# A Mamba layer and a gated feed-forward on one core: one small activation group moved three places earlier in ScalarE's written order

## The chip, the cores and the metric

One core of a Trainium2 chip runs the whole program. The metric is the device time of one execution in microseconds. Three executions of the kernel before took 948.22, 945.62 and 947.51 us, so the median is 947.51 us.

## The reference, cut to what matters

The input is a batch of 4 sequences of 2048 tokens with 256 channels, in 32-bit floats. Two residual layers follow one another:

```
x = x + mamba(layernorm(x))      # layernorm 1 ahead of it, layernorm 2 inside it, at its end
x = x + rwkv_ffn(layernorm(x))   # layernorm 3 ahead of it

# mamba
xz = x_in @ W_in;  x, z = xz[..., :256], xz[..., 256:]
proj = x @ W_x                                  # 256 + 16 + 16 columns
delta = softplus(proj[..., :256] @ W_dt + b_dt)
dA = exp(delta * A)                             # for each of 16 states
h_t = dA_t * h_(t-1) + (delta * x)_t * B_t      # a scan over the 2048 tokens, for each channel and state
y = sum over the states of h_t * C_t, + x * D
res = (y * silu(z)) @ W_out + x_in
res = (res - mean) * rsqrt(var + eps) * ln_g + ln_b

# rwkv_ffn, with x_prev the token before
r = sigmoid(mix_r(x, x_prev) @ W_r.T);  k = mix_k(x, x_prev) @ W_k.T
out = r * (square(relu(k)) @ W_v.T)
```

The three layer norms each need 1 / sqrt(var + eps). The kernel computes it on ScalarE as Exp(-0.5 * Ln(var + eps)).

## The kernel before, in words

Tokens are cut into 16 chunks of 512 (4 chunks to a sequence). The program is a chain of steps t = -1 to 15, written out by hand for each engine. Step t runs the scan of chunk t and, between its pieces, the projections for chunk t + 1, the output product of chunk t - 1, the feed-forward of chunk t - 2, and the statistics of layer norm 1 for chunk t + 2. All this is in the order in which each engine's own queue is written. Nothing is reordered at run time, and engines meet only at semaphores.

A step has 16 columns n = 0 to 15, one for each state of the scan. For column n and each half h of the channels:

- ScalarE writes exp(delta * A) of 128x512 elements into one of three PSUM banks (`exps`, L726, tile da_ps).
- VectorE runs the scan over it (L1114). It reads da_ps and dbx. In the 9 columns of `SPLITS` it leaves the result in the bank and then multiplies it by C itself (L1130 by halves, L1121 whole). In the 7 others the scan writes to hg in SBUF and GpSimd multiplies by C (L615).
- GpSimd makes dbx = u * B for two columns at a time (L600), up to six columns ahead.
- TensorE adds hg up over the states in PSUM (L1400), one or two columns behind.

Three banks for 32 halves means that ScalarE can run at most one and a half columns ahead of the scans. Where a chunk is not the last of its sequence, ScalarE also copies the last element of every column to `carry` (L737 for split columns, L732 for the others), and such a copy stands in its queue ahead of the next exp.

All other work of ScalarE is placed between the exps by the table `ACT_TURN`. It gives each stage a place from 0 to 31. Places 2n and 2n + 1 belong to column n, and the exp of column n + 1 (half 0 or half 1) is issued first at each place, then the stages. Where several stages share a place, their order is that of the `if` statements in `step`. `VEC_TURN`, `PE_TURN` and `POOL_TURN` do the same for the other engines. The stages that matter here:

- `sum1` (place 15), `sq1` (16): the sums and squares of layer norm 1 for chunk t + 2, L669 and L677.
- `rs1`: `rsqrt(1, ...)`, the Ln at L684 and the Exp at L686, both on 128x4 elements. It runs in the steps 0 to 13. GpSimd's `scale_mean` (L621, place n = 13) reads its result, and `norm1` (place 3 of the next step) reads both.
- `x0` (18), `x1` (22): a scaled copy of a projection (L774).
- `tanh` (place 19): two Tanh activations of 128x512 out of the banks of r0 and r1 (L801), in the steps 2 to 15. TensorE may write `wo0` only after r1's bank is read, and `wo1` only after r0's.
- `ln_exp` (place 20): the load of a table set, L945.
- `sq20` (22), `sq21` (23), `rs2` (23): squares of the wo0 and wo1 banks (L932) and again L684 and L686. VectorE's `affine` (L1143) reads the result.

ScalarE computes Exp, Tanh, Softplus and Ln from tables of which one set is loaded at a time. The kernel names three sets and loads them by hand:

```
LN_EXP = "natural_log_exp_and_others"
SOFTPLUS = "softplus"
EXP_TANH = "exp_and_others"
```

In each step `sp` (place 10) loads SOFTPLUS (L883), runs two softplus, and loads EXP_TANH (L886). `ln_exp` loads LN_EXP (L945) at place 20, behind the Tanh. From there to place 10 of the next step LN_EXP stays loaded: it is the set in which all Ln of the step are computed. Copy, Identity, Relu and Square are run in all three.

Of the kernel before, what the change touches and what calls it, by code (L numbers as in the profile page):

```python
# [42 lines left out]


ACT_TURN = dict(prev=0, norm1=3, hT1=3, xnT1=5, xnT0=4, hT0=5, bc=6, k0=8, sp=10, z0=11, z1=13, gT0=11, gT1=12,
                sum1=15, sq1=16, x0=18, tanh=19, ln_exp=20, rs1=22, x1=22, sq20=22, sq21=23, rs2=23, k1=24, square=24,
                sum30=26, sum31=27, sum3_set=27, sq3=28, rs3=29, ev0=31, ev1=31, norm3=31)
VEC_TURN = dict(mix1=5, mix0=7, gate=9, z0=13, z1=15, u0=17, u1=20, x20=24, x21=25, v0=30, v1=30)
PE_TURN = dict(hT1=1, xnT1=1, xnT0=1, hT0=2, dt0=2, bc=2, dt1=2, k0=2, z0=2, z1=3, gT0=3, gT1=4, r0=5, x0=5, r1=6,
               x1=6, wo1=7, wo0=7, k1=7, xa1=9, xa0=9, xD=13, v0=10, v1=11, xo0=13, xo1=13)  # L50
# [1643 lines left out]
```

## Time and profile before

| | |
|---|---|
| median of 3 runs | 947.51 us |
| profiled execution, its own time | 948.22 us |
| its span | 946.4 us |
| mean granted TensorE clock | 0.982 |
| busy, DVE / POOL / PE / ACT | 94% / 92% / 91% / 89% |

The span runs from the first to the last instruction of the program in the profile. The 1.8 us between the span and the execution's own time lie around it. DVE is VectorE, ACT is ScalarE, POOL is GpSimd, PE is TensorE, and PEld is TensorE's loading of weights. In a row of a timeline the first number is the start in us, the second the length in us. "x2" says that two instructions that follow one another were merged. Brackets at its end give the idle time before it and whose work ended it.

### The profile page before, as it was taken

The numbers are of one execution on the slowest core, as the hardware profiler recorded it, in microseconds if no ns is written. First come the engines' busy times: TensorE is split into PE (matmuls) and PEld (weight loads), VectorE is DVE, ScalarE is ACT, GpSimd is POOL, SyncE is SP. The second block draws the span as 40 slices with busy tenths as digits, with TensorE's granted clock in tenths as the row PEclk, the third lists the DMA queues.
The fourth block names the chain that finished last, engine by engine and source line by source line (L and its number), as shares of the span: only waits on it lengthen the run. The fifth ranks groups of instructions, "written<-read, shape, count | busy, mean of one in ns | idle before, by whom it ended". The sixth has DMA issues, their size and how long they took to land.

```text
span 946.4 us, 15753 instructions
## 1 busy us (share of the span) xinstructions
PE 860.7 (91%) x5024; PEld 680.9 (72%) x5024; DVE 890.9 (94%) x1054; ACT 841.1 (89%) x2039; POOL 874.1 (92%) x398
## 2 busy tenths in 40 slices
PE   8765679989999898999989899998989999899998
PEld 5544466868768686787867688686877868678876
DVE  5899999999999999999999999999999999998896
ACT  5776988999999999998999999998999999978875
POOL 4999998999989999999999999999998999999960
PEclk9987898999999999999999999999999999999999
DMA  7535445373543646344364634536453463634231
GB/s 237 226 136 179 175 158 202 135 244 137 189 152 138 246 173 227 143 161 188 134 247 179 212 131 166 211 134 248 177 199 140 146 235 134 225 141 171 90 101 45
DMA packets 49938, 163.60 MB, mean 173 GB/s; under 512 B 5248, under 2 KB 33152, under 8 KB 33600
## 3 DMA queue, kind: packets, MB, share of 16 engines
q1 hardware_dynamic: 48528, 161.27, 46.5%
q0 software_dynamic: 512, 1.31, 0.5%
q8 instruction: 40, 0.66, 0.3%
q14 instruction: 42, 0.34, 0.1%
q10 hardware_dynamic: 816, 0.02, 0.1%
HBM read 153.15 MB, written 9.44 MB: 172 GB/s over the span
## 4 chain that ended last, share of the span: by engine, by line
ACT 42%; PE 24%; DVE 19%; issue 13%; POOL 1%; DVEq 0%; ACTq 0%; POOLq 0%
ACT da_ps L726 14%; DVE hg L1114 6%; PE w_ps L1409 6%; DVE da_ps L1114 5%; PE y_ps L1400 5%; DVE hg L1130 4%; PE w_ps L1433 4%; ACT xres L952 2%; ACT h_tok L677 2%; ACT L883 2%; PE w_ps L1442 2%; PE w_ps L1445 2%; ACT h_tok L663 2%; ACT spare L677 2%; ACT L886 2%
## 5 line engine op out<-in xcount | busy, mean ns | idle before, releaser
L600 POOL TENSOR_TENSOR dbx<-u,b_ring 128x2048 f32<-128x2048 f32 x127 | 578.2, 4554 | 26.2 <-DVE hg L1114 26.1
L726 ACT ACTIVATE da_ps<-delta,a_neg 128x512 f32<-128x512 f32 x512 | 340.6, 683 | 17.0 <-DVE hg L1130 8.1
L1114 DVE TENSOR_TENSOR_SCAN da_ps<-da_ps,dbx 128x512 f32<-128x512 f32 x283 | 332.3, 1213 | 20.8 <-ACT da_ps L726 20.5
L615 POOL TENSOR_TENSOR hg<-hg,c_ring 128x1024 f32<-128x1024 f32 x114 | 270.3, 2373 | 4.5 <-DVE hg L1114 4.5
L1114 DVE TENSOR_TENSOR_SCAN hg<-da_ps,dbx 128x512 f32<-128x512 f32 x229 | 265.0, 1203 | 5.6 <-ACT da_ps L726 5.3
L1400 PE MATMUL y_ps<-ident,hg 128*128 128x128 f32 x2048 | 256.3, 276 | 11.5 <-POOL hg L615 11.5
L1400 PEld LDWEIGHTS y_ps<-ident,hg 128*128 128x128 f32 x2048 | 236.3, 143 | 37.8 <-issue 17.4
L1130 DVE TENSOR_TENSOR hg<-da_ps,c_ring 128x512 f32<-128x512 f32 x250 | 158.1, 673 | 0.0
L1409 PE MATMUL w_ps<-xnT_ring,w_in 128*128 128x512 f32 x120 | 61.5, 637 | 15.3 <-ACT xT L774 14.8
L1442 PE MATMUL w_ps<-w_rT,mixed 128*128 128x256 f32 x240 | 61.7, 380 | 0.0
L1445 PE MATMUL w_ps<-w_r_prev,mixed 128*128 128x256 f32 x240 | 61.6, 379 | 0.0
L1409 PE MATMUL w_ps<-mixed,w_kT 128*128 128x512 f32 x120 | 57.5, 603 | 3.9 <-DVE mixed L1167 3.9
L1433 PE MATMUL w_ps<-w_vT,kact 128*128 128x256 f32 x232 | 56.0, 385 | 4.5 <-ACT xres L952 4.2
L1433 PE MATMUL w_ps<-w_in,xnT_ring 128*128 128x256 f32 x248 | 58.7, 380 | 0.8 <-ACT delta L766 0.8
L1433 PE MATMUL w_ps<-w_out,gated 128*128 128x256 f32 x248 | 58.7, 379 | 0.0
L1409 PE MATMUL w_ps<-xnT_ring,w_dtx 128*128 128x512 f32 x120 | 57.8, 606 | 0.0
L1433 PEld LDWEIGHTS w_ps<-w_in,xnT_ring 128*128 128x128 f32 x248 | 45.9, 190 | 13.1 <-issue 7.2
L1442 PEld LDWEIGHTS w_ps<-w_rT,mixed 128*128 128x128 f32 x240 | 44.4, 190 | 11.6 <-issue 6.7
L1433 PEld LDWEIGHTS w_ps<-w_vT,kact 128*128 128x128 f32 x232 | 41.8, 190 | 12.1 <-ACT xres L952 7.5
L1445 PEld LDWEIGHTS w_ps<-w_r_prev,mixed 128*128 128x128 f32 x240 | 45.6, 190 | 6.2
L1433 PEld LDWEIGHTS w_ps<-w_out,gated 128*128 128x128 f32 x248 | 44.7, 190 | 4.8
L1409 PEld LDWEIGHTS w_ps<-xnT_ring,w_in 128*128 128x128 f32 x120 | 22.4, 198 | 34.7 <-issue 15.5
(216 smaller groups left out, 1265.7 us busy)
## 6 DMA issues: line engine op xcount, KB each, us to landing
c_ring<-bc_rows_dram SPq DMA_DIRECT2D x64, 1024.0 KB, 4.8
b_ring<-bc_rows_dram SPq DMA_DIRECT2D x63, 1024.0 KB, 5.0
xres<-in_L_attn_x_in_dram SPq DMA_DIRECT2D x16, 512.0 KB, 5.1
x_tok<-in_L_attn_x_in_dram SPq DMA_DIRECT2D x15, 512.0 KB, 6.6
out_dram<-r_out SPq DMA_DIRECT2D x14, 512.0 KB, 3.4
bc_rows_dram<-bc_rows SPq DMA_DIRECT2D x64, 16.0 KB, 4.8
w_in<-in_L_attn_W_in_dram SPq DMA_DIRECT2D x2, 256.0 KB, 4.3
x_tok<-in_L_attn_x_in_dram SPq DMA_DIRECT2D x2, 256.0 KB, 4.6
```

The source lines that it names most:

```text
L600: pool.tensor_tensor(dbx[:, at:at + 2, :, :], u[:, ip, :, :].unsqueeze(1).to_broadcast([P, 2, KH, LC]), b.unsqueeze(2).to_broadcast([P, 2, ...
L615: pool.tensor_tensor(part, part, c_of(n, k).unsqueeze(2).to_broadcast([P, k, KH, LC]), ALU.mult).then_inc(s["g_pool"], k)
L663: last = act.activation(dst[j], src[j], ACT.Identity, scale=rs[j], bias=nm[j])
L677: last = act.activation(spare[:, j, :], src[:, j, :], ACT.Square, bias=nm[ln][:, j:j + 1], accum_out=sq[ln][:, j:j + 1])
L726: act.activation(da_of(n, h), delta[:, ip, h, :], ACT.Exp, scale=a_neg[:, h, n:n + 1]).then_inc(s["da_ready"], 1)
L1114: dve.tensor_tensor_scan(out, da_of(n, h), dbx[:, dbx_of(t, n), h, :], 0.0, ALU.mult, ALU.add).then_inc(s["scan_done"], 1)
L1130: last = dve.tensor_tensor(hg[:, n % H_RING, h:h + 1, :], da_ps[:, at:at + 1, :], c_of(n), ALU.mult)
L1400: last = pe.matmul(y_tok[:, b, h * P:(h + 1) * P], hg[:, n % H_RING, h, b * P:(b + 1) * P], ident[:, :], is_transpose=True, start=n == 0 a ...
L1409: last = pe.matmul(out, w[:, k, cols], x[:, k, :], start=k == 0, stop=k == KH - 1)
L1433: last = pe.matmul(by_block(out)[:, b, :], xT_[:, k, tokens], w[:, k, :], start=b == 0 and k == 0 and not begun, stop=k == KH - 1, skip_gr ...
L1442: pe.matmul(by_block(out)[:, b, :], h_of[:, k, at_b + 1:at_b + 1 + P], w_rT[:, k, :], start=k == 0, stop=False)
L1445: last = pe.matmul(by_block(out)[:, b, :], h_of[:, k, at_b:at_b + P], w_r_prev[:, k, :], start=False, stop=k == KH - 1)
```

## The change

One number in `ACT_TURN`: `rs1` goes from place 22 to place 19. In `step`, the statement of `rs1` stands ahead of that of `tanh`, and `ln_exp` is at place 20.

```diff
 ACT_TURN = dict(prev=0, norm1=3, hT1=3, xnT1=5, xnT0=4, hT0=5, bc=6, k0=8, sp=10, z0=11, z1=13, gT0=11, gT1=12,
-                sum1=15, sq1=16, x0=18, tanh=19, ln_exp=20, rs1=22, x1=22, sq20=22, sq21=23, rs2=23, k1=24, square=24,
+                sum1=15, sq1=16, x0=18, tanh=19, ln_exp=20, rs1=19, x1=22, sq20=22, sq21=23, rs2=23, k1=24, square=24,
                 sum30=26, sum31=27, sum3_set=27, sq3=28, rs3=29, ev0=31, ev1=31, norm3=31)
```

The order of ScalarE in a step from 2 to 13, before: exp of column 10 half 1, Tanh, Tanh, exp of column 11 half 0, load of LN_EXP, exp of column 11 half 1, exp of column 12 half 0, Ln, Exp (`rs1`), squares of wo0. In the changed source: exp of column 10 half 1, Ln, Exp (`rs1`), Tanh, Tanh, exp of column 11 half 0, load of LN_EXP, exp of column 11 half 1, exp of column 12 half 0, squares of wo0. Nothing else in the source differs.

## Rows read from the trace of the kernel before

**Rows 1.** Page, part 1: busy us, share and instructions of each engine.
```profile
PE 860.7 (91%) x5024; PEld 680.9 (72%) x5024; DVE 890.9 (94%) x1054; ACT 841.1 (89%) x2039; POOL 874.1 (92%) x398
```

**Rows 2.** Page, part 4: the chain that ended last, by engine.
```profile
ACT 42%; PE 24%; DVE 19%; issue 13%; POOL 1%; DVEq 0%; ACTq 0%; POOLq 0%
```

**Rows 3.** One window: length; PE, PEld, DVE, ACT, POOL busy; PEclk, DMA share, GB/s.
```profile
497.00:553.00 56.00, 52.87 (x314) 41.89 (x313) 54.36 (x63) 53.08 (x135) 53.86 (x24) 1.00 0.50 181
```

**Rows 4.** Waits: who waited for whom, us in total, times, longest us.
```profile
POOL dbx L600 <- DVE hg L1114: 26.1, 15, 2.9
...
DVE da_ps L1114 <- ACT da_ps L726: 20.5, 20, 1.8
```

**Rows 5.** ScalarE's groups by line: count, busy us, mean ns, idle before.
```profile
L886 ACT ACT_TABLE_LOAD x15 | 19.2, 1283 | 0.3
L945 ACT ACT_TABLE_LOAD x15 | 19.2, 1283 | 0.3
...
L684 ACT ACTIVATE lv<-sq,eps 128x4 f32<-128x4 f32 x44 | 12.6, 287 | 0.5
...
L686 ACT ACTIVATE rs<-lv 128x4 f32<-128x4 f32 x44 | 9.0, 205 | 1.4
```

**Rows 6.** GpSimd's reader of rs1, line L621: one for each step that has rs1.
```profile
L621 POOL TENSOR_TENSOR nr<-nm,rs x14: 191/220/259, 74.5 to 798.6; 128x4 f32<-128x4 f32 x14
```

**Rows 7.** ScalarE's timeline, step 8, columns 10 to 12.
```profile
504.70 0.68 ACT L726 ACTIVATE da_ps<-delta,a_neg 128x512 f32<-128x512 f32 x1
505.31 1.06 ACT L801 ACTIVATE r_out<-w_ps 128x512 f32<-128x512 f32 x2
506.27 0.69 ACT L726 ACTIVATE da_ps<-delta,a_neg 128x512 f32<-128x512 f32 x1
506.98 1.28 ACT L945 ACT_TABLE_LOAD   x1
508.28 1.30 ACT L726 ACTIVATE da_ps<-delta,a_neg 128x512 f32<-128x512 f32 x2
...
509.62 0.28 ACT L684 ACTIVATE lv<-sq,eps 128x4 f32<-128x4 f32 x1
509.93 0.20 ACT L686 ACTIVATE rs<-lv 128x4 f32<-128x4 f32 x1
510.13 0.38 ACT L932 ACTIVATE h_tok<-w_ps 128x256 f32<-128x256 f32 x1
...
511.77 0.17 ACT L737 ACTIVATE carry<-da_ps 128x2 f32<-128x2 f32 x1 [0.22 <-DVE hg L1130]
```

**Rows 8.** VectorE's timeline of the same stretch.
```profile
508.23 2.33 DVE L1114 TENSOR_TENSOR_SCAN da_ps<-da_ps,dbx 128x512 f32<-128x512 f32 x2
510.47 1.26 DVE L1130 TENSOR_TENSOR hg<-da_ps,c_ring 128x512 f32<-128x512 f32 x2
```

**Rows 9.** TensorE's timeline of the same stretch.
```profile
508.14 1.89 PE L1433 MATMUL w_ps<-w_out,gated 128*128 128x256 f32 x8
...
510.31 1.89 PE L1433 MATMUL w_ps<-w_out,gated 128*128 128x256 f32 x8
```

**Rows 10.** ScalarE and VectorE, step 7, the last of its sequence.
```profile
452.40 1.30 ACT L726 ACTIVATE da_ps<-delta,a_neg 128x512 f32<-128x512 f32 x2
...
452.54 2.33 DVE L1114 TENSOR_TENSOR_SCAN da_ps<-da_ps,dbx 128x512 f32<-128x512 f32 x2
```

**Rows 11.** ScalarE, then VectorE, step 0.
```profile
62.62 1.30 ACT L726 ACTIVATE da_ps<-delta,a_neg 128x512 f32<-128x512 f32 x2
...
64.37 2.33 DVE L1114 TENSOR_TENSOR_SCAN da_ps<-da_ps,dbx 128x512 f32<-128x512 f32 x2
```

**Rows 12.** ScalarE, then VectorE, step 1.
```profile
115.32 1.30 ACT L726 ACTIVATE da_ps<-delta,a_neg 128x512 f32<-128x512 f32 x2
...
117.13 2.33 DVE L1114 TENSOR_TENSOR_SCAN da_ps<-da_ps,dbx 128x512 f32<-128x512 f32 x2
...
122.60 1.23 DVE L1114 TENSOR_TENSOR_SCAN da_ps<-da_ps,dbx 128x512 f32<-128x512 f32 x1 [0.82 <-ACT da_ps L726]
```

## The prediction

> **What bounds the kernel now.** I read four views, from coarse to fine. Part 1 of the page [rows 1] shows four engines within five points of each other, VectorE first with 94%. Part 4 [rows 2] gives the chain that ended last: 42% on ScalarE, 24% on TensorE, 19% on VectorE. So the path changes engine all the time, and no single engine's total decides. A window over step 8 [rows 3] has 54.36 us of VectorE, 53.86 of GpSimd, 53.08 of ScalarE and 52.87 of TensorE in 56 us, with TensorE at the full granted clock. In the steady steps VectorE is therefore busy all but some 1.5 us, and whatever holds it up for longer than that is time lost. The waits [rows 4] say what holds it up: the scan (L1114) waited 20.5 us in total for the exp on ScalarE (L726), 20 times. GpSimd waits for VectorE (26.1 us) and doesn't hold it up. So the question is: how late does the change make an exp, and how much earlier than its scan was it ready before?
>
> **What the edit adds: table sets.** In the source two activations of 128x4 move by three places. But between the old place and the new one lies the load of LN_EXP (`ln_exp`, place 20). At place 19 the set that the hand-written loads left is EXP_TANH, from `sp`, and by its name and by the kernel's own switch ahead of every Ln it has no Ln. The Tanh right behind `rs1` needs EXP_TANH again. The trace of before has three loads in each step (two of their groups are in [rows 5], the third, L883, repeats them) and all are at hand-written lines, as nothing runs there without its set. I take it that whoever turns the source into a program puts a load ahead of an activation whose function is not in the set loaded. The count can be 0 (nothing is put in, and Ln is read from the wrong set), 1 or 2. One is too few: ahead of the Ln something with Ln must come, and ahead of the Tanh, or already ahead of the small Exp, EXP_TANH must come back. The hand-written load at place 20 stays and puts LN_EXP in again for `rs2`. I take 2 more loads in each step that has `rs1`, so five in place of three. GpSimd's reader of `rs1` ran 14 times [rows 6], so it is 28 more loads.
>
> A switch costs 1283 ns busy [rows 5]. In the timeline [rows 7] the exp ahead of the load ends at 506.27 + 0.69 = 506.96, the load starts at 506.98, and the next exp starts at 508.28: 1.30 us from start to start, with 0.02 us on each side, and no further gap. I take 1.30. The Trainium skill, in "ScalarE: Activation LUTs", section "What ACT_TABLE_LOAD costs", adds about 1.38 us of drain to the 1.28 us of load for every switch to another set, 2.66 us in all. By that page 28 more switches would add a further 28 x 1.38 = 39 us to the sum below, an estimate of 1021 us. The trace doesn't agree: the engine goes on 0.02 us behind the load.
>
> **How late ScalarE gets.** Step 8 [rows 7]: exp(10,1) ends at 504.70 + 0.68 = 505.38, and the Tanh pair started at 505.31, as neighbours overlap by some 0.07. Now there come: a load to 506.68, Ln of 0.28 [rows 7] to 506.97, a load to 508.28, Exp of 0.20 to 508.49, so the Tanh starts at about 508.42. That is 3.11 us later. Everything behind it is later by as much: exp(11,0), the load of LN_EXP, exp(11,1), exp(12,0). Behind exp(12,0) the old `rs1` is gone: from 509.62 to 510.13, 0.51 us. From the squares of wo0 on ScalarE is thus 3.11 - 0.51 = 2.60 us late.
>
> **What of it reaches VectorE.** Exp(11,1) ended at 508.28 + 0.69 = 508.97. Its scan is the second of the pair that ran from 508.23 to 510.56 [rows 8], and a scan takes 1.22, so it started at 509.34. The slack was 0.37. Now exp(11,1) ends at 512.08, and the scan starts 0.03 later, at 512.11: 2.77 us late. Exp(11,0) is late as well, but by less against its scan (506.96 against 508.23, slack 1.27), so exp(11,1) decides. Behind it VectorE has its multiplications for column 11 and more scans without a gap, and they all move by 2.77. Then ScalarE's next exp, (12,1), stands behind the copy of column 11 (L737), which already waited 0.22 us for VectorE [rows 7]. It moves by VectorE's 2.77, and ScalarE's own 2.60 fits in under it. So neither can catch up: VectorE has no spare time but what it spends waiting for ScalarE, and ScalarE waits for VectorE inside the same loop of three banks. Each of the following waits is hung on something that has moved too.
>
> In step 7, a last chunk of a sequence without carry copies [rows 10], exp(11,1) ended at 452.40 + 0.69 = 453.09 and its scan started at 452.54 + 2.33 - 1.22 = 453.65: slack 0.56, late by 3.11 + 0.03 - 0.56 = 2.58. Steps 2 to 13 are nine steps of the first kind and three of the second (3, 7, 11): 9 x 2.77 + 3 x 2.58 = 32.7 us.
>
> In the steps 0 and 1 there is no Tanh at place 19 and ScalarE is further ahead. In step 0 [rows 11] exp(11,1) ended at 63.31 and its scan started at 65.48: slack 2.17, late by 0.97. In step 1 [rows 12] the slack is 118.24 - 116.01 = 2.23, late by 0.91, but here VectorE then waited 0.82 us for an exp that stands behind a TensorE product, which the change does not move. That leaves 0.1. Together 1.1.
>
> **The other engines.** The Tanh frees the banks for wo0 and wo1. It ended at 505.31 + 1.06 = 506.37 and now ends at 509.48. TensorE's product for wo0 took 2.3 us with its residual and ended at 508.14 + 1.89 = 510.03 [rows 9]; it now ends at about 511.8, and the squares of wo0 start at 510.13 + 2.60 = 512.73. For wo1 it is about 514.0, ahead of squares that stand behind exp(12,1) at 514.7. So it is hidden, with 0.9 and 0.7 us to spare; without that cover it would cost the difference. GpSimd reads `rs1` at column 13, long after both places, and its dbx may run ahead of the scans, so it only waits longer. Layer norm 1 gains nothing from an earlier `rs1`: its norm is at place 3 of the next step. SyncE's loads wait for columns and move with them.
>
> **Sum.** 32.7 + 1.1 = 33.8 us on the profiled execution's 948.2, which is 946.4 of span and 1.8 around it: 982.0. That execution lies 0.7 above the median of the runs, so I predict 981.3 us. Bounds: with no slack at all in any of the 14 steps, 14 x 3.11 = 43.5 more, so 991. With all of VectorE's present wait for exps (20.5 us in 16 steps, 1.3 a step) swallowed, 33.8 - 14 x 1.3 = 15.6, so 963.
>
> **Rivals.**
> 1. Half swallowed. The waits of VectorE in other places (20.5 us [rows 4]) shrink as it comes late to them. For it: they are of the right size. Against: the copies and exps ahead of them wait for VectorE itself, and move with it. 963 to 973.
> 2. More than the sum. The Tanh comes too late for TensorE, the squares wait, `rs2` and VectorE's affine after them. With the 0.7 to 0.9 us to spare used up and as much again lost, 14 x 0.7 = 10 more: about 991. For it: TensorE has only 3 us free in a step. Against: the times worked out above.
> 3. The change does not do that: no load is put in, and the two run in the set that is there. Then exp(11,1) is 0.49 us late against slacks of 0.37 and 0.56, 9 x 0.15 = 1 us more, about 949, no change. For it: the trace has no load that isn't at a hand-written line. Against: then Ln would be read from a set without it, and the three hand-written loads a step, 3.8 us of a full engine, would have had no reason. The Trainium skill, same page, section "Table sets: the hidden batching unit", says that a function missing from the active set doesn't fault but gives a wrong, smooth result, and that the compiler normally loads a set ahead of each activation that needs one; no run here shows it yet.
> 4. Faster. With no load put in, and ScalarE setting the pace behind exp(12,0), the 0.51 us that leave the stretch ahead of the squares bring `rs2` and the affine forward by up to 0.5 in 14 steps: 941. It decides only if ScalarE is the late one at exp(12,1), and there it waited 0.22 us for VectorE [rows 7], which speaks against it.
>
> 5. Each added switch costs as much again as the 1.30 us of the row, because it stands between two small activations that depend on one another: 28 x 1.30 = 36 us more, about 1018. Against: the three loads a step of now stand behind quite different work and have 0.3 us of idle time in all 15 [rows 5]. It is the price of the rule of "ScalarE: Activation LUTs" (the Trainium skill) weighed above.
>
> **How the numbers follow.** The forecast has 0.73, rival 1 0.11, rival 2 0.07, rival 3 0.05, rivals 4 and 5 0.02 each. Rivals 1, 2 and 5 and the forecast's own spread (974 to 989) are all slower, so slower has 0.93, same 0.05, faster 0.02; a difference of 0.3%, 2.8 us, is about the least that a measurement tells from none. The range is 966 to 991: it takes in most of rival 1 and reaches the bound without slack.
>
> **What would show it.** Right: 28 more table loads than before, two around each `rs1`, all of some 1283 ns, on lines 684, 686 or 801. The Tanh about 3.1 us behind exp(10,1) in place of directly. In 12 steps a new wait of the scan (L1114) for L726 of some 2.6 us at column 11, so that this wait grows from 20.5 to about 50 us. The steps some 58.6 us long, where the exp(11,1) of step 7 and that of step 8 are 508.28 - 452.40 = 55.9 apart now [rows 7, 10]. Wrong: no more loads than before; a load with a gap behind it; or the new wait there and an old one gone. If steps are longer by more than 2.8 us, TensorE's wo0 will be what the squares wait for.

## The result, and the profile after

The changed kernel took 980.06 us (median of 3 runs, 979.85 to 980.82) against 947.51 before: 1.035 times as long, 95% interval 1.0325 to 1.0375. Predicted were 981.3 us, in a range of 966 to 991. Its profiled execution, which is not one of the three, took 982.90 us with a span of 981.1 us, against 948.22 us and 946.4.

The page of the changed kernel, parts 1 and 4, the lines that answer to [rows 1] and [rows 2]:

```profile
PE 871.7 (89%) x5024; PEld 682.0 (70%) x5024; DVE 893.4 (91%) x1054; ACT 876.4 (89%) x2067; POOL 874.2 (89%) x398
...
ACT 52%; PE 17%; issue 15%; DVE 14%; POOL 1%; DVEq 0%; ACTq 0%; POOLq 0%
```

ScalarE has 2067 instructions in place of 2039, 28 more, and 35.3 us more of busy time. The other engines have the instruction counts they had, and the busy time of PEld, VectorE and GpSimd changed by 2.5 us at most. TensorE's rose by 11.0 us (860.7 to 871.7) for the same 5024 instructions; why is left open, and the account below doesn't use it. VectorE's share fell from 94% to 91% as the span grew. The chain now lies 52% on ScalarE (42% before). This share alone shows little: in the kernel with `rs1` at place 20 below, which is as slow, it is 42%. One step of the changed kernel in a window, as in [rows 3] (length; PE, PEld, DVE, ACT and POOL busy; PEclk, DMA share, GB/s):

```profile
509.00:568.00 59.00, 53.56 (x313) 41.85 (x314) 54.80 (x63) 55.83 (x138) 52.71 (x24) 1.00 0.47 173
```

In 59 us ScalarE is busy 55.8, more than VectorE (54.8) or GpSimd (52.7). ScalarE's groups by line, as in [rows 5]:

```profile
L945 ACT ACT_TABLE_LOAD x15 | 19.2, 1283 | 0.3
...
L684 ACT ACT_TABLE_LOAD x14 | 18.0, 1283 | 0.2
L686 ACT ACT_TABLE_LOAD x14 | 18.0, 1283 | 0.2
```

The 28 instructions are table loads: 14 ahead of the Ln at L684 and 14 ahead of the Exp at L686, none at a line that loads a set by hand. The mean is 1283 ns, the same as of the old ones. ScalarE's timeline in step 8, as in [rows 7]:

```profile
523.77 1.28 ACT L684 ACT_TABLE_LOAD   x1
525.07 0.30 ACT L684 ACTIVATE lv<-sq,eps 128x4 f32<-128x4 f32 x1
525.38 1.28 ACT L686 ACT_TABLE_LOAD   x1
526.68 0.20 ACT L686 ACTIVATE rs<-lv 128x4 f32<-128x4 f32 x1
526.79 1.06 ACT L801 ACTIVATE r_out<-w_ps 128x512 f32<-128x512 f32 x2
527.74 0.69 ACT L726 ACTIVATE da_ps<-delta,a_neg 128x512 f32<-128x512 f32 x1
528.45 1.28 ACT L945 ACT_TABLE_LOAD   x1
529.75 1.30 ACT L726 ACTIVATE da_ps<-delta,a_neg 128x512 f32<-128x512 f32 x2
...
531.09 0.36 ACT L932 ACTIVATE h_tok<-w_ps 128x256 f32<-128x256 f32 x1
...
532.91 0.17 ACT L737 ACTIVATE carry<-da_ps 128x2 f32<-128x2 f32 x1 [0.44 <-DVE hg L1130]
```

The reader should see two things. The order is load, Ln, load, Exp, Tanh, exp(11,0), hand-written load of L945, exp(11,1). And each of the loads is 1.30 us from its start to the start of what follows (523.77 to 525.07, 525.38 to 526.68). VectorE at the same place, as in [rows 8]:

```profile
528.57 1.23 DVE L1114 TENSOR_TENSOR_SCAN da_ps<-da_ps,dbx 128x512 f32<-128x512 f32 x1 [1.89 <-POOL dbx L600]
530.47 1.23 DVE L1114 TENSOR_TENSOR_SCAN da_ps<-da_ps,dbx 128x512 f32<-128x512 f32 x1 [0.68 <-ACT da_ps L726]
531.61 1.27 DVE L1130 TENSOR_TENSOR hg<-da_ps,c_ring 128x512 f32<-128x512 f32 x2
```

Before, the two scans and two multiplications of column 11 ran without a gap. Now both scans wait, 1.89 + 0.68 = 2.57 us in all. The second wait is put down to exp(11,1), the first to GpSimd's dbx, which had ended last before it:

```profile
524.04 4.52 POOL L600 TENSOR_TENSOR dbx<-u,b_ring 128x2048 f32<-128x2048 f32 x1
```

But `B_LEAD` is 4, so GpSimd makes dbx four and five columns ahead, and this one is for the columns 14 and 15; the scan of column 11 doesn't read it. The scan starts 0.14 us behind the end of exp(11,0) (527.74 + 0.69). In step 7, where the profile names the exp, it starts 0.12 us behind it (470.12 and 470.24). So both waits are for exps, and it is the later one, exp(11,1), that sets how late VectorE goes on. ScalarE's next exp waits behind the carry copy for VectorE (0.44 us at 532.91, 0.22 before), so the two engines are late together. The waits over the whole span, as in [rows 4]:

```profile
DVE da_ps L1114 <- ACT da_ps L726: 44.2, 41, 1.9
POOL dbx L600 <- DVE hg L1114: 32.6, 17, 3.5
POOL hg L615 <- ACT carry L732: 26.0, 10, 2.8
...
PE w_ps L1426 <- ACT r_out L801: 18.5, 12, 1.7
...
DVE da_ps L1114 <- POOL dbx L600: 5.7, 3, 1.9
```

The scan's wait for the exp grew from 20.5 to 44.2 us. With the 5.7 us put down to dbx (in the steps 4, 8 and 12, the case above) it is 49.9.

### The profile page after: what moved, and what is told of

It is laid out like the page before. It is cut to its first block, busy times and chain, and to the rows that moved or that the text cites. A ratio compares the mean times of both kernels' runs of the same rounds, so it can differ in the third digit from the quotient of the medians.

```text
span 981.1 us, 15781 instructions
## 1 busy us (share of the span) xinstructions
PE 871.7 (89%) x5024; PEld 682.0 (70%) x5024; DVE 893.4 (91%) x1054; ACT 876.4 (89%) x2067; POOL 874.2 (89%) x398
## 4 chain that ended last, share of the span: by engine, by line
ACT 52%; PE 17%; issue 15%; DVE 14%; POOL 1%; DVEq 0%; ACTq 0%; POOLq 0%
ACT da_ps L726 17%; DVE hg L1130 4%; PE w_ps L1409 4%; DVE da_ps L1114 4%; PE y_ps L1400 3%; DVE hg L1114 3%; PE w_ps L1433 2%; ACT spare L677 2%; ACT xres L952 2%; ACT h_tok L677 2%; ACT L883 2%; ACT spare L669 2%; ACT L886 2%; ACT h_tok L663 2%; ACT L684 2%
## 5 line engine op out<-in xcount | busy, mean ns | idle before, releaser
L1114 DVE TENSOR_TENSOR_SCAN da_ps<-da_ps,dbx 128x512 f32<-128x512 f32 x283 | 334.1, 1215 | 50.2 <-ACT da_ps L726 44.2
L615 POOL TENSOR_TENSOR hg<-hg,c_ring 128x1024 f32<-128x1024 f32 x114 | 269.3, 2364 | 30.5 <-ACT carry L732 26.0
```

Of the source, the lines that this page charges most:

```text
L615: pool.tensor_tensor(part, part, c_of(n, k).unsqueeze(2).to_broadcast([P, k, KH, LC]), ALU.mult).then_inc(s["g_pool"], k)
L1114: dve.tensor_tensor_scan(out, da_of(n, h), dbx[:, dbx_of(t, n), h, :], 0.0, ALU.mult, ALU.add).then_inc(s["scan_done"], 1)
```

## The experiments

The theory: the source moves two small activations across a table switch, and two loads are put in for it. What they cost is the lateness of exp(11,1) beyond its slack, in each of the 12 steps with a Tanh. The rivals are the move itself, the late Tanh (TensorE), and a price of 1.30 us for a load wherever it stands. Each kernel was timed beside the kernel before.

### rs1 at place 21: moved, but behind the switch

```diff
-                ... ln_exp=20, rs1=22, ...
+                ... ln_exp=20, rs1=21, ...
```

> The kernel before with rs1 at place 21: behind the load of LN_EXP, ahead of exp(12,0), so one place earlier and with no added table load. If the added loads are the cause (theory): exp(12,0) comes 0.5 us later against more than 1 us of slack, no change, 947.5 within 0.3%. If the order itself is (rival: an early rs1 holds up what stood ahead of it): a part of the 32 us, some 5 us or more.

Measured: 947.91 us, ratio 1.0006, interval 0.9994 to 1.0018. ScalarE has 2039 instructions, so no load was added. An earlier `rs1` costs nothing as long as it stays behind L945.

### rs1 at place 20: ahead of the switch, behind the Tanh

```diff
-                ... ln_exp=20, rs1=22, ...
+                ... ln_exp=20, rs1=20, ...
```

> The kernel before with rs1 at place 20: behind the Tanh and exp(11,0), but still ahead of the load of LN_EXP. Theory: again two added loads, and exp(11,1) as late as in the changed kernel (3.1 us against 0.37 to 0.56 of slack), but the Tanh and exp(11,0) on time: 980, as the changed kernel. Rival (the late Tanh holds up TensorE and that costs a part): clearly faster than 980, by as much as that part, 5 us or more.

Measured: 982.64 us, ratio 1.037 (1.0355 to 1.0386), which overlaps that of the changed kernel. VectorE's timeline and its wait in this kernel:

```profile
524.96 1.22 DVE L1114 TENSOR_TENSOR_SCAN da_ps<-da_ps,dbx 128x512 f32<-128x512 f32 x1
528.86 1.23 DVE L1114 TENSOR_TENSOR_SCAN da_ps<-da_ps,dbx 128x512 f32<-128x512 f32 x1 [2.68 <-ACT da_ps L726]
```

```profile
DVE da_ps L1114 <- ACT da_ps L726: 51.5, 31, 2.7
```

Here exp(11,0) and its scan (524.96) are on time, and the whole lateness stands in one wait of 2.68 us ahead of the second scan. In the changed kernel the step loses about as much (2.57), spread over two waits. TensorE's timeline of the changed kernel shows why a Tanh on time brings nothing, with the wo0 product that answers to [rows 9]:

```profile
527.91 0.66 PE L1426 MATMUL w_ps<-ident,xnT_ring 128*128 128x128 f32 x4 [1.67 <-ACT r_out L801]
528.40 1.89 PE L1433 MATMUL w_ps<-w_out,gated 128*128 128x256 f32 x8
```

TensorE waited 1.67 us for the Tanh, in 12 steps (18.5 us in the waits above), and the product still ended at 530.29, ahead of the squares that want it at 531.09. In the kernel with place 20 that wait is not in the list, and the kernel is no faster. By the medians it is 2.6 us slower. In its profiled execution three steps took 59.4 us where others of their kind took 58.8, and they have a granted TensorE clock of 0.97 where the others have 1.00; that is 1.8 us of it. The rival of the late Tanh falls.

### Two loads and nothing else

```diff
                             if late:
                                 act.preload_act_table_set(EXP_TANH)
+                            if more:
+                                act.preload_act_table_set(LN_EXP)
+                                act.preload_act_table_set(EXP_TANH)
                             tanh_r(mark, c)
```

> The kernel before with rs1 left at place 22, and two table loads by hand (LN_EXP, EXP_TANH) ahead of the Tanh at place 19 in the 12 steps 2 to 13, which change nothing in what is computed. Theory: exp(11,1) 2.62 us late, less 0.37 or 0.56 of slack, plus 0.03: 9 x 2.28 + 3 x 2.09 = 26.8, so 974. Rival (the move of rs1 itself matters): clearly less than that. Rival (each load costs its whole 1.30 wherever it stands): 24 x 1.30 = 31, 979.

Measured: 975.55 us, ratio 1.0294 (1.0279 to 1.0309), so 26.4 to 29.3 us more. The theory's 26.8 is inside, the 31 of a full price are not. In the profiled execution the steps 2 to 13 are 27.4 us longer than before, read from the loads at L886 as explained in the section on why: 2.35 to 2.38 us in each of the nine steps with carry copies (2.28 expected), and 2.01 to 2.03 in the steps 3, 7 and 11 (2.09 expected). VectorE in step 8 of this kernel:

```profile
522.98 1.23 DVE L1117 TENSOR_TENSOR_SCAN da_ps<-da_ps,dbx 128x512 f32<-128x512 f32 x1 [1.47 <-ACT da_ps L726]
524.88 1.23 DVE L1117 TENSOR_TENSOR_SCAN da_ps<-da_ps,dbx 128x512 f32<-128x512 f32 x1 [0.68 <-ACT da_ps L726]
```

### One load, of the set that is already there

The same edit with the second of the two loads alone.

> The same with one load (EXP_TANH again, which is there already). Theory: exp(11,1) 1.32 late, less the slack: 9 x 0.98 + 3 x 0.79 = 11.2, so 958.7; the first load pays for the slack, the second costs its whole 1.30 in each of 12 steps. Rival (each load costs its whole length): 15.6, so 963. Rival (half of any delay is swallowed elsewhere): 955 or less. Rival (a load of the set that is already there costs nothing): 947.5.

Measured: 959.18 us, ratio 1.0128 (1.0108 to 1.0148), so 10.2 to 14.0 us more: 11.2 is inside, 15.6 and the half-swallowed 7.5 are not. ScalarE and VectorE in step 8 of this kernel:

```profile
509.27 1.28 ACT L894 ACT_TABLE_LOAD   x1
510.56 1.09 ACT L801 ACTIVATE r_out<-w_ps 128x512 f32<-128x512 f32 x2
```

```profile
514.26 1.23 DVE L1116 TENSOR_TENSOR_SCAN da_ps<-da_ps,dbx 128x512 f32<-128x512 f32 x1 [0.68 <-ACT da_ps L726]
```

The redundant load takes 1.28 us like any other. The loads at L886 give the shift of this kernel against the one before, at step 0 of the kernel before, then at the steps 0, 2 and 14 of this one (the kernel before has 156.95 at step 2 and 825.64 at step 14):

```profile
45.86 1.28 ACT L886 ACT_TABLE_LOAD   x1
```

```profile
46.07 1.28 ACT L886 ACT_TABLE_LOAD   x1
...
154.89 1.28 ACT L886 ACT_TABLE_LOAD   x1
...
835.53 1.28 ACT L886 ACT_TABLE_LOAD   x1
```

From step 2 to step 14 the shift goes from -2.06 to 9.89 us, so the twelve steps with the load are 11.95 us longer. One load costs 11 to 12 us, and the second 16 more by the medians (975.55 - 959.18) and 15.4 by L886, where 12 x 1.30 is 15.6: the first uses up the slack, the second is paid in full. That is the dose that the theory asks for.

### One load where ScalarE waits anyway

```diff
                             if at(f"{mark}k{m}"):
+                                if more and m == 0:
+                                    act.preload_act_table_set(LN_EXP)
                                 relu_k(m, mark)
```

> The kernel before with one table load by hand (LN_EXP again) at place 8 of the steps 2 to 13, directly ahead of the Relu of k0, where ScalarE waited 1.20 us for TensorE in each step. Theory (a load costs what it makes the next exp late beyond what is idle): 1.30 - 1.20 = 0.1 in 12 steps, so 948 to 949. Rival (a load costs 1.30 wherever it stands, as ScalarE is full): 963.

Measured: 948.69 us, ratio 1.0007 (0.9992 to 1.0022), at most 2 us. First ScalarE's timeline of the kernel before, then of this one, at column 4 of step 7:

```profile
486.27 0.60 ACT L760 ACTIVATE kact<-w_ps 128x512 f32<-128x512 f32 x1 [1.20 <-PE w_ps L1409]
```

```profile
483.32 1.28 ACT L915 ACT_TABLE_LOAD   x1
484.62 0.60 ACT L760 ACTIVATE kact<-w_ps 128x512 f32<-128x512 f32 x1
```

The 1.20 us of waiting for TensorE are gone and the load stands in their place. Twelve loads (L915) of 15.4 us in sum, on an engine that is 91% busy with them, cost nothing that the timed runs can tell from none:

```profile
L915 ACT ACT_TABLE_LOAD x12 | 15.4, 1283 | 0.2
```

The loads at L886 resolve it: from step 2 to step 13 the shift grew by 1.28 us, over eleven of the loads, where 0.1 us each was expected.

### rs1 at place 19, with the switch moved along

```diff
-                ... ln_exp=20, rs1=19, ...
+                ... ln_exp=19, rs1=19, ...
-                    if more and not start and at("rs1"):
-                        rsqrt(1, t + 3)
 ...
                     if pre and not start and at("ln_exp"):
                         act.preload_act_table_set(LN_EXP)
+                    if more and not start and at("rs1"):
+                        rsqrt(1, t + 3)
```

> The changed kernel with its switch sorted: ln_exp at place 19 too, and rs1 behind it, so the order is exp(10,1), Tanh, Tanh, load of LN_EXP, Ln, Exp, exp(11,0), exp(11,1). rs1 stays at place 19, and no load is added. Theory: exp(11,0) is 1.30 + 0.50 late against 1.27 of slack (0.53) and exp(11,1) 0.50 late against 0.37, which is covered by the first: about 12 x 0.5 = 6, so 953. Rival (place 19 itself is the cost): near 980.

Measured: 955.85 us, ratio 1.0071 (1.0054 to 1.0088), so 5.1 to 8.3 us more; the medians differ by 8.0, where 6 was expected. ScalarE and VectorE of this kernel in step 8:

```profile
510.48 1.28 ACT L943 ACT_TABLE_LOAD   x1
...
512.22 1.90 ACT L726 ACTIVATE da_ps<-delta,a_neg 128x512 f32<-128x512 f32 x3
```

```profile
513.02 2.35 DVE L1114 TENSOR_TENSOR_SCAN da_ps<-da_ps,dbx 128x512 f32<-128x512 f32 x2 [0.63 <-ACT da_ps L726]
```

No load was put in, and place 19 costs 5 to 8 us where it cost 32.5. What is left is exp(11,0) behind the load and the two small activations: its scan waits 0.63 us (0.53 expected). So 24 to 27 of the 32.5 us go with the two added switches.

### A faster kernel by the same reading

The slack rule points the other way as well: an exp that is late now can be made earlier. In the kernel before, VectorE's longest wait that comes back in most steps stands behind the block of `sp`:

```profile
549.36 1.23 DVE L1114 TENSOR_TENSOR_SCAN da_ps<-da_ps,dbx 128x512 f32<-128x512 f32 x1 [1.27 <-ACT da_ps L726]
```

`first_decays` is in that block, and GpSimd reads it only at column 12 or later.

```diff
                     if pre and not start and at("sp"):
                         act.preload_act_table_set(SOFTPLUS)
                         for m in range(2):
                             softplus(m)
                         act.preload_act_table_set(EXP_TANH)
-                        if (t + 1) % CPB:
-                            first_decays(t + 1, nxt)
 ...
+                    if pre and not start and place == 12 and (t + 1) % CPB:
+                        first_decays(t + 1, nxt)
```

The other kernel has 14 in place of 12.

> The kernel before with one other edit: first_decays (two small Exp on ScalarE, 0.51 us, L742) taken out of the block of two loads and two softplus at place 10 and put at place 14, where ScalarE is ahead. In the steps with it the scan waited 1.27 us behind that block, and in step 7's predecessor without it 0.55. Theory: 0.43 less of that wait in each of 12 steps, so up to 5 us faster, 942 to 943. Rival (the gain is eaten, as GpSimd or the carry copies are the next bound, or place 14 has no room): 947.

> The same with first_decays at place 12. Theory: as at 14, 942 to 943, if ScalarE has caught up by then; it waits 0.38 us for VectorE there at its carry copy, so about 0.1 us of the 0.5 may come back as a new wait: 943 to 944. Rival: 947.

(The 0.55 us of wait belong to step 7 itself, whose next chunk opens a sequence, not to the step before it as the first of these says.) Measured: place 14 944.07 us, ratio 0.9949 (0.9930 to 0.9968); place 12 942.96 us, ratio 0.9932 (0.9915 to 0.9949). Both are faster than the kernel before, by 3 to 8 us. Between themselves they can't be told apart. VectorE with place 12, in the same step as the row above, then the waits with place 12 and with place 14:

```profile
546.44 1.22 DVE L1114 TENSOR_TENSOR_SCAN da_ps<-da_ps,dbx 128x512 f32<-128x512 f32 x1
548.54 1.23 DVE L1114 TENSOR_TENSOR_SCAN da_ps<-da_ps,dbx 128x512 f32<-128x512 f32 x1 [0.88 <-ACT da_ps L726]
```

```profile
DVE da_ps L1114 <- ACT da_ps L726: 16.1, 19, 1.5
```

```profile
DVE da_ps L1114 <- ACT da_ps L726: 13.6, 17, 1.1
```

The wait of 1.27 us is 0.88, and the sum of 20.5 is 16.1 and 13.6. By the loads at L886, each of the nine steps from 2 to 13 that have `first_decays` is 0.35 to 0.40 us shorter in both kernels (0.43 expected), and the steps 3, 7 and 11, which don't have it, are as long as before within 0.02.

## Why the prediction was right, and which terms were off

**The count of loads.** Two more in each of 14 steps was the chosen value, and 14 and 14 were found. Left open was whether the second would stand ahead of the small Exp or the Tanh. It stands ahead of the Exp: what was put in for the Ln didn't serve the Exp behind it. Rivals 3 and 4, without added loads, are out. What `rs1` would take at place 19 with no load added and the switch left at 20 was not run; the nearest are place 21 (no change) and the switch moved along (5 to 8 us).

**The price of a switch.** 1.30 us from the row held at the new places, between small dependent activations. Rival 5 did not come: in step 8 ScalarE goes on 0.02 us behind each load. The Trainium skill ("ScalarE: Activation LUTs", "What ACT_TABLE_LOAD costs") adds a drain of 1.38 us to each switch; the rows before and after have 0.02 us on either side of a load, so the trace disagrees, and the measurement decides.

**How late ScalarE gets.** 3.11 us were worked out. In the changed kernel the Tanh starts at 526.79 behind an exp(10,1) that began at 523.07, 3.72 us, against 0.61 before: 3.11.

**What reaches VectorE.** The load at L886 stands at place 10 of every step, ahead of the edit, so its shift from one kernel to the other adds up what the steps have lost. The kernel before, steps 1, 2 and 14, then the changed one:

```profile
98.56 1.28 ACT L886 ACT_TABLE_LOAD   x1
...
156.95 1.28 ACT L886 ACT_TABLE_LOAD   x1
...
825.64 1.28 ACT L886 ACT_TABLE_LOAD   x1
```

```profile
101.30 1.28 ACT L886 ACT_TABLE_LOAD   x1
...
159.34 1.28 ACT L886 ACT_TABLE_LOAD   x1
...
860.32 1.28 ACT L886 ACT_TABLE_LOAD   x1
```

The shift is 2.74 us at step 1, 2.39 at step 2 and 34.68 at step 14. Between the last two lie the steps 2 to 13: 32.29 us, predicted 32.7. Step by step those with carry copies lost 2.76 to 2.79 (predicted 2.77), and the steps 3, 7 and 11 lost 2.43 each (predicted 2.58). Of the 0.15 missing, 0.12 (read in step 7) are a small gap that was there before: VectorE's affine started at 458.33, 0.03 us behind the end of the scan ahead of it, as `rs2` had just ended (458.29). Now, with `rs1` gone from ahead of `rs2`, it starts at 476.72, 0.09 us ahead of that scan's end (476.81), as neighbours on VectorE do. The prediction had said that nothing behind column 11 could catch up, and that is off by this much.

**Steps 0 and 1** can't be judged from one execution. Predicted were 1.1 us. At step 0's place 10 the shift is already 2.10 us, before any changed instruction has run, and at step 2 it is 2.39, so the two steps together lost 0.29. But the kernel with one load, whose edit begins in step 2, went from a shift of 0.21 to -2.06 in the same two steps: 2.27 us less with nothing changed in them. What comes ahead of step 0's place 10 varies as well: the shift there is 2.00 with place 21 and 1.95 with the decays at place 12. TensorE's granted clock isn't full in these steps and differs between executions (from 80 to 100 us it is 0.73 before and 0.79 with one load); that this is the cause is not shown. So of the 34.7 us between the spans, 32.3 were lost in the steps 2 to 13, 0.3 in the steps 0 and 1, and 2.1 ahead of the edit. The forecast for the steps 2 to 13 is high by 0.4. That the medians differ by 32.55 and not by 33.8 says nothing of the 1.1 us, as executions of one kernel differ by more than that (945.62 to 948.22 before); that the whole comes out within 1.3 us is in part luck.

**The other engines.** TensorE's wo0 was predicted to be done 0.9 us ahead of the squares; it was done 0.8 ahead (530.29 and 531.09). That GpSimd "only waits longer" holds for the time, but the waits show one that I had not named: L615 now waits 26.0 us, 10 times, for the carry copy of columns 9 and 10 (L732), which stands in ScalarE's queue behind exp(12,0) and is as late as that. No scan waits for dbx behind it (the three waits that the profile puts down to dbx are the case of the first section), so it costs nothing here. The half-swallowed gain (rival 1) and the extra loss (rival 2) did not come.

## What to carry to other kernels

Before an activation is moved in a written order, look at which table set is loaded at its new place: two activations of 0.5 us in sum, moved by three places, cost 32.5 us because a switch stood between. The price of anything put in a queue is not its length but what it makes the next needed result late beyond its slack: here the slack was 0.4 to 0.6 us at one place, and at another ScalarE waited 1.2 us anyway; twelve loads cost 12 us at the first and 1 to 2 at the second. Two rows give the slack, the end of the producer and the start of the consumer, and the same two rows show where a move makes a kernel faster. A wait's releaser is worth a second look: here the one named three times made data that the waiting scan doesn't read.

## What the runs showed that I had not expected

A load of the set that is already in the engine takes the same 1283 ns (12 at L894, 12 at L915), and isn't skipped. And for Ln and Exp in direct succession under EXP_TANH two loads were put in, one ahead of each, though the kernel's own LN_EXP serves both; which set the load ahead of the Ln brings in, the trace doesn't show. The Trainium skill ("ScalarE: Activation LUTs", "Table sets: the hidden batching unit") gives one load for ln(x) then exp(x), as `natural_log_exp_and_others` has both; here the rows have one ahead of each of the two, in all 14 steps. The Trainium skill also says there that a load is put ahead of every activation that needs one, and in this the trace agrees.
